# Layer 0's sums: one tile of each step loaded by GpSimd, three by SyncE

## What was changed

GpSimd issues the load of tile 0 of each step and SyncE those of tiles 1, 2 and 3. Each of the two now reads from the table only the slots that it loads: one register in place of four on GpSimd, three in place of four on SyncE. The semaphores count accordingly.

```diff
-def slot_values(kn, e, regs, st, which, first=0):
-    e.load(regs, kn.slot_reg[which:which + 1, bass.ds(st.i * G + first * G, G)])
+def slot_values(kn, e, regs, st, which, js=range(G)):
+    e.load(regs, kn.slot_reg[which:which + 1, bass.ds(st.i * G + js[0], len(js))])
     return [e.snap(g, min_val=0, max_val=(T if which % 64 == 0 else NB) - 1) for g in regs]
...
-            e.wait_ge(r[f"ld{st.ring}"], st.eighth * 32 + 32)
-            e.wait_ge(r[f"ld_first{st.ring}"], st.eighth * 32 + 32)
+            e.wait_ge(r[f"ld{st.ring}"], st.eighth * 48 + 48)
+            e.wait_ge(r[f"ld_first{st.ring}"], st.eighth * 16 + 16)
...
         def sync(e, ch):
             def load(st):
-                tiles = slot_values(kn, e, kn.slot_regs["sync"], st, 0)
+                tiles = slot_values(kn, e, kn.slot_regs["sync"][1:G], st, 0, range(1, G))
                 wait_step(e, r["summed"], st, RING)
                 wait_step(e, r["kept"], st, RING)
-                for j in range(2, G):
-                    e.dma_start(r["rows"][:, st.ring, j, :], kn.by_dst[bass.ds(tiles[j] * P, P), :]
+                for j in range(1, G):
+                    e.dma_start(r["rows"][:, st.ring, j, :], kn.by_dst[bass.ds(tiles[j - 1] * P, P), :]
                                 ).then_inc(r[f"ld{st.ring}"], 16)
...
         def gpsimd(e, ch):
             def load(st):
-                tiles = slot_values(kn, e, kn.slot_regs["gpsimd"], st, 0)
+                tiles = slot_values(kn, e, kn.slot_regs["gpsimd"][0:1], st, 0, range(1))
...
-                for j in range(2):
-                    e.dma_start(r["rows"][:, st.ring, j, :], kn.by_dst[bass.ds(tiles[j] * P, P), :]
-                                ).then_inc(r[f"ld_first{st.ring}"], 16)
+                e.dma_start(r["rows"][:, st.ring, 0, :], kn.by_dst[bass.ds(tiles[0] * P, P), :]
+                            ).then_inc(r[f"ld_first{st.ring}"], 16)
```

## The computation

```python
msg = alpha[:, :, None] * xh[row]
out = jax.ops.segment_sum(msg, col, num_segments=n)
deg = jax.ops.segment_sum(jnp.ones((row.shape[0],), xl.dtype), col, num_segments=n)
out = jnp.where(deg[:, None, None] > 0, out, xh)
```

## Where the time went without the edit

| | |
|---|---|
| time, median of 3 runs | 8703.21 us (8701.1 to 8722.19) |
| the profiled execution: time, span | 8746.66 us, 8744.7 us |
| the stage, first load issued to last sum | 3364.3 to 3845.5 us |
| granted TensorE clock, mean of the span | 0.672 |
| 3364 to 3850 us: busy PE, DVE, ACT, POOL | 320.27, 298.46, 324.49, 248.56 us |
| 3364 to 3850 us: granted clock, DMA share | 0.75, 0.44 |
| SyncE's load to landing, median | 2.1 us |

### One profiled run, no edit

One profiled execution on the slowest core, in us unless ns is written; L12 is line 12 of the kernel. 1 busy time (PEld: TensorE's weight loads), 2 busy tenths in 40 slices (PEclk: granted clock), 3 DMA queues, 4 the chain that ended last, 5 costly groups with the idle time before them and its releaser, 6 DMA issues. The chain is left out here.

```text
span 8744.7 us, 132070 instructions
## 1 busy us (share of the span) xinstructions
PE 5059.9 (58%) x25390; PEld 3838.2 (44%) x25391; DVE 4621.2 (53%) x15350; ACT 2590.8 (30%) x6676; POOL 4406.9 (50%) x4764
## 2 busy tenths in 40 slices
PE   6666666612444444654455545666665556777776
PEld 4444444402333334543444433344444444555554
DVE  8555555533444444673333335766666665555555
ACT  2333333301222224670000004623222233333332
POOL 0255555435666665555555552056555524555553
PEclk9776666655555556776555566877777766767676
DMA  1233333341111113422222221022222212222221
GB/s 50 71 102 102 101 101 103 96 36 40 48 48 48 48 49 93 120 72 61 58 59 59 59 58 28 21 59 59 57 58 58 57 30 55 54 54 53 54 52 47
DMA packets 858675, 541.08 MB, mean 62 GB/s; under 512 B 652276, under 2 KB 757576, under 8 KB 858184
## 3 DMA queue, kind: packets, MB, share of 16 engines
q1 hardware_dynamic: 710536, 239.88, 12.3%
q0 software_dynamic: 148032, 300.00, 11.7%
HBM read 411.68 MB, written 127.68 MB: 62 GB/s over the span
## 5 line engine op out<-in xcount | busy, mean ns | idle before, releaser
L1333 POOL DMA_INDIRECT l2e_rows<-l_rows,l2e_idx x832 | 836.6, 1006 | 889.0 <-DVE l2e_idx L1341 651.5
L1333 POOL DMA_INDIRECT l3e_rows<-l_rows,l3e_idx x832 | 797.8, 959 | 793.8 <-DVE l3e_idx L1341 524.1
L813 POOL DMA_INDIRECT src_records<-sort_rec,sort_idx x784 | 760.8, 970 | 783.1 <-DVEq L706 536.4
L1333 POOL DMA_INDIRECT l1e_rows<-l_rows,l1e_idx x832 | 786.7, 946 | 661.9 <-DVE l1e_idx L1341 369.4
L1201 POOL DMA_INDIRECT dst_rows<-l0d_out,l0d_idx x832 | 822.0, 988 | 468.4 <-issue 240.1
L866 DVE TENSOR_TENSOR acc<-acc,l1e_pR 128x128 f32 x832 | 238.4, 287 | 881.4 <-DMA l0m_rows<-dst_rows 691.3
L1508 PE MATMUL l1e_pG<-k_weights,l1e_dT 64*128 64x128 f32 x1664 | 241.7, 438 | 680.3 <-ACT l1e_dT L1528 419.6
L2259 PE MATMUL l3e_pH<-l3e_dT,k_weights 50*128 50x256 f32 x832 | 390.8, 561 | 349.5 <-DMA run_ml<-h_nodes 336.4
L1165 PE MATMUL l0d_pT<-identb,l0d_oh 128*128 128x128 bf16 x832 | 126.3, 307 | 688.1 <-DVE l0d_oh L1146 343.1
L1508 PEld LDWEIGHTS l1e_pG<-k_weights,l1e_dT 64*128 64x128 f32 x1664 | 183.4, 302 | 758.8 <-ACT l1e_dT L1528 386.4
L1173 PE MATMUL l0d_pX<-table,l0d_ohT 128*128 x1664 | 455.3, 453 | 90.1 <-issue 73.5
(11 more groups left out here) (416 smaller groups left out, 14175.2 us busy)
## 6 DMA issues: line engine op xcount, KB each, us to landing
sort_rows<-lo_rows SPq DMA_DIRECT2D x196, 256.0 KB
sort_rec<-rec SPq DMA_DIRECT2D x98, 472.0 KB
l0m_rows<-dst_rows SPq DMA_DIRECT2D x416, 66.0 KB, 2.1
l0m_rows<-dst_rows POOLq DMA_DIRECT2D x416, 66.0 KB
l1e_rec<-src_records SPq DMA_DIRECT2D x832, 32.0 KB
l2e_lrow<-dst_local SPq DMA_DIRECT2D x208, 128.0 KB
l3e_rec<-src_records SPq DMA_DIRECT2D x832, 25.0 KB
l0d_meta<-src_records SPq DMA_DIRECT2D x832, 6.0 KB
```

The lines of the kernel that those rows point to most:

```text
L813: e.indirect_dma_start(kn.by_src_rec[:, :], bass.IndirectOffsetOnAxis(ap=r["idx"][:, st.quad, j:j + 1], axis=0), r["rec"][:, st.quad, j, : ...
L1333: e.indirect_dma_start(r["rows"][:, st.quad, j, 0:width], None, table[:, :], bass.IndirectOffsetOnAxis(ap=r["idx"][:, st.quad, j:j + 1], a ...
```

## Measured

The edit cost 0.85% of the run time.

| | before | after |
|---|---|---|
| time, median of 10 runs | 8706.97 us | 8779.09 us |
| profiled execution, span | 8744.7 us | 8827.2 us |
| the stage, first load issued to last sum | 3364.3 to 3845.5, 481 us | 3368.1 to 3927.2, 559 us |

The changed kernel is slower: the ratio of the times is 1.0085, 95% interval 1.0067 to 1.0102, some 72 us. In the two traces the stage alone grew by 78 of the 82.5 us by which the spans differ; what follows it takes about 4899 us in the one and 4900 us in the other.

What follows compares the result with a forecast made beforehand. Issuing engines bound layer 0's sums: GpSimd 2.24 us per step before, SyncE 1.64 + 0.53 - 0.05 = 2.12 us, 2.19 with gaps, after. Saving 0.05 us over 208 steps takes 8703 to about 8692 us; predicted 8691 us, range 8660 to 8727.

Steps and rivals of the forecast that it cites:

- GpSimd paces before, at 2.24 us per step: Loop of layer 0's sums, before: GpSimd's DMA issues and gaps set the pace, eight steps taking 17.93 us.
- After the change SyncE paces: Same loop, after: GpSimd's step falls to about 1.6 us, so SyncE sets the pace at 2.19 us.
- the 0.6 us per step that it was said to have to spare: SyncE before, same loop: its closest two steps start 1.64 us apart, leaving 0.6 us spare per step.
- VectorE does not bind: Same loop: VectorE's waits go away; without them it needs about 3.8 us for two steps.
- A third issue costs SyncE 0.53 us: SyncE's step in the loop: one more DMA issue adds 0.86 less 0.33, or 0.53 us.
- One register fewer gives back, as an estimate, 0.05 us: SyncE's slot load in the loop: reading three registers in place of four was estimated to save 0.05 us per step.
- the forecast step of 2.19 us: SyncE's step after: 2.12 us, or 2.19 us if it has half of GpSimd's about 1.1 us of longer gaps.
- The rest of SyncE's step, 1.64 us with two issues: SyncE in the loop before: its closest two steps start 1.64 us apart, the base of its forecast step.
- the 11 us that the forecast had the change gain: Whole kernel: 0.05 us per step over 208 steps, 11 us off, from 8703 to about 8692 us.
- The rival, that SyncE's gaps stretch and its step becomes 2.4 us: Loop: SyncE's gaps stretch as GpSimd's or more, kernel 8735 us; chance of slower by over 0.3% was 0.21.
- Nothing outside the stage changes: Rest of the kernel, outside the loop of layer 0's sums: no change in time was forecast.

## Looking back

### Why the prediction was wrong

The prediction was about 8691 us; the kernel took 8779 us, 0.85% more than the 8707 us of before, above the top of the range, 8727 us. The main cause: SyncE reads the slots of each step with one instruction, and cutting it from four registers to three made it take 668 ns in place of 298 ns, on the engine that paces the stage after the change. With four registers read again on SyncE and nothing else undone, so with its three issues still in place, the changed kernel took 8698.7 us, 0.9987 (0.9970 to 1.0005) of the kernel before.

- **GpSimd paces before, at 2.24 us per step: held.** Its register load alone made longer, from 326 to 732 ns, made the kernel 0.71% slower (0.44 to 0.97%); the same done to SyncE, from 298 to 667 ns, changed nothing (ratio 1.0002, 0.9986 to 1.0017).
- **After the change SyncE paces: held.** In the trace after, GpSimd waits for landed tiles 239 us in all, and SyncE's loads land no later than before (1.8 us against 2.1 us from issue to landing). SyncE itself waited 117 us in the loop before, which is the 0.6 us per step that it was said to have to spare, and 3 us after. VectorE does not bind either: it waits 180 us for tiles.
- **A third issue costs SyncE 0.53 us: held.** The issues stand 0.53 us apart in the timelines of both kernels.
- **"One register fewer gives back, as an estimate, 0.05 us": this step failed.** It cost 0.37 us where 0.05 us was to be gained. The estimate took the price to fall with the count, without a row for a load of any other count; the traces before hold only loads of four in this stage. The 0.42 us between the two, over 208 steps, is 87 us, and the distance from 8691 us to 8779 us is 88 us. With it the forecast step of 2.19 us becomes 2.61 us; the trace after has 2.59 us in the loop.
- **The rest of SyncE's step, 1.64 us with two issues: held within 0.1 us.** With four registers and three issues the step is 2.20 us in the loop, and 1.64 + 0.53 is 2.17 us. The sum left out 0.06 us, by which the instruction that bounds the values read grew (103 against 47 ns, with three issues in place of two). Over eight steps it is 2.27 us each, no less than GpSimd's 2.24 us before: so the split, with its register load made cheap, has little to win. The 8 us by which that kernel was faster are not clear of zero, and the 11 us that the forecast had the change gain were not shown by any run.
- **The rival, that SyncE's gaps stretch and its step becomes 2.4 us, had the direction and the engine, but neither the cause nor the size.** It gave 8735 us, where 8779 us were measured. It let the gaps stretch as GpSimd's do; they grew by one instruction, at every step alike (662 to 681 ns).
- **Nothing outside the stage changes: held.** What follows the stage takes 4899 us before and 4900 us after.

The register load is visible in the trace, but it is no part of the busy times, so it must be asked for by its own line. The Trainium skill, Runtime: NRT & Kernel Launch, says under "Instruction fetch mechanics" that a register load costs about 200 ns per register even in bulk. What each register adds from one to three agrees with that here, where the table that is read lies in on-chip memory: 467 and 668 ns for two and three on SyncE are 201 ns apart, and 290, 519 and 732 ns on GpSimd 213 to 229 ns. For four registers it does not, at 298 and 326 ns, and the measurement decides. By that rule alone, an estimate, a load of three would have been cheaper than one of four by 0.2 us in place of the forecast's 0.05 us, and the kernel about 30 us faster than forecast.

Why four registers are so much cheaper is not shown; only counts from one to four were run. That the count matters, and not whether the three begin at the first or the second slot of the step, is shown: with SyncE loading tiles 0 to 2, and so reading three registers from the first slot on, the load took 668 ns as well, and the kernel 8773 us.

### What to carry to other kernels

When work moves to another engine, add up that engine's whole step, its register loads too, from rows of each instruction; where the edit gives an instruction a form that the trace does not hold, here three registers for four, its price is unknown, and a form already in the trace (read four, use three) is the safer edit. Here the costlier instruction was free on an engine with room to spare (8708 against 8707 us, on SyncE with two issues). On the engine that paced, it cost its full length at every step on SyncE, and about three quarters of it on GpSimd (0.31 of 0.41 us). Before trading the pacing engine for another, compare the two sums: here they were 2.24 and 2.27 us, and there was little to win.

### What the runs showed of the hardware

One instruction that loads registers from a table in on-chip memory took, by count: one 290 ns on GpSimd; two 467 ns on SyncE and 519 ns on GpSimd; three 668 ns and 732 ns; four 298 ns and 326 ns. The durations are narrow (662 to 681 ns for three on SyncE), and those for three on SyncE were the same with two issues beside them as with three (667 and 668 ns).

TensorE ran at a lower clock in the kernels whose loads came late, though its work was the same. The stage's busy time by engine with the granted clock (PE, its weight loads as PEld, DVE, ACT, POOL, then clock as a share of full speed, DMA share, GB/s), after:

```profile
3369.00:3927.00 558.00, 356.22 (x1664) 318.68 (x1664) 293.16 (x1247) 321.90 (x832) 134.75 (x312) 0.66 0.39 101
```

And with SyncE's four registers back:

```profile
3334.00:3811.00 477.00, 316.92 (x1664) 278.93 (x1664) 293.32 (x1246) 324.50 (x832) 134.25 (x312) 0.76 0.48 118
```

The same 1664 matmuls took 356 us at a mean clock of 0.66 and 317 us at 0.76, means between the levels of 1.2 and 2.4 GHz. The busy times of VectorE and ScalarE hardly differ. The lower clock is taken here as a consequence of the late loads: TensorE had 202 us without a matmul after and 160 us with the four registers back, and SyncE's loads, which set the pace, waited for the other engines some 3 us in all. That the clock costs nothing of its own was not tried apart.
